# First attention pass of all chunks with one 512-wide exponential, and tiles of their own for the last chunk's second pass, in a decoder layer on one core

## The diff under test

In the first pass of chunks 0 to 6, VectorE subtracts the row maxima of 8 heads in place behind its maximum (mx), ScalarE takes the exponential of all 512 columns in one instruction in the same bank (e1, part 0), VectorE sums it by heads (the new unit s0), ScalarE squares it in place (e1, part 1) and VectorE sums the squares (sq). Before, ScalarE negated and scaled the maxima and took eight 64-wide exponentials, each with a bias and an accumulated sum. The last chunk's first pass keeps its form. The last chunk's second pass gets tiles of its own: probabilities, their transposition, the normalised output and its transposition in hbf, the memory of the mixer's scan tile hb, and the small tiles (den_l, bnst_l, mv_l, sdev_l, gate_l, gmax_l) in proj; it gets semaphores of its own as well, so its waits no longer count chunk 6's steps (before(7) is -1). The durations, PHASE and LOOK of the scheduler change too, so that the order of the units, and with it the banks, changes on every engine. Left out below are the same substitutions for the remaining uses.

```diff
@@ -119,7 +119,7 @@
     for c in range(CHUNKS):
         for t in range(TT):
             for hf in range(2):
-                got += [("sc1", c, t, hf), ("mx", c, t, hf)] + [("e1", c, t, hf, q) for q in range(2 if wide1(c) else 3)]
+                got += [("sc1", c, t, hf), ("mx", c, t, hf), ("e1", c, t, hf, 0)] + ([] if wide1(c) else [("s0", c, t, hf)]) + [("e1", c, t, hf, 1)]
                 got.append(("sq", c, t, hf))
         got.append(("ent", c))
         if c % 2:
@@ -135,6 +135,11 @@
 def wide2(c):
 
     return c >= CHUNKS - 2
+
+
+def before(c):
+
+    return c - 1 if c < CHUNKS - 1 else -1
 
 
 def norm2(c, w):
...
@@ -316,13 +321,15 @@
     elif kind == "sc1":
         part(PE, TURN, ("query", c, last), ("kv", b), ("value", 0, BATCH - 1), takes=(u,))
     elif kind == "mx":
-        part(DVE, 2 * EV if wide1(c) else EV, ("sc1", *key))
+        part(DVE, 2 * EV, ("sc1", *key))
     elif kind == "e1" and wide1(c):
         part(ACT_, EV, ("mx", *u[1:4]), ("sq", c, i - 2, u[3]), ("w3", c, FB // FG - 1, last))
+    elif kind == "s0":
+        part(DVE, EV, ("e1", *key, 0), ("ent", c - 1))
     elif kind == "e1":
-        part(ACT_, 1.35 if u[4] < 2 else EV, ("mx", *u[1:4]), ("ent", c - 1))
+        part(ACT_, EV, ("mx", *u[1:4]) if u[4] == 0 else ("s0", *u[1:4]))
     elif kind == "sq":
-        part(DVE, 2 * EV if wide1(c) else EV, ("e1", *key, 1 if wide1(c) else 2), gives=(("sc1", *key),))
+        part(DVE, 2 * EV if wide1(c) else EV, ("e1", *key, 1), gives=(("sc1", *key),))
     elif kind == "ent":
         part(DVE, 1.4, ("sq", c, last, 1))
     elif kind == "mean":
@@ -343,18 +350,20 @@
     elif kind == "dn":
         part(DVE, EV, ("e2", *key, 0))
     elif kind == "e2":
-        part(ACT_, EV if wide2(c) else 1.54, ("sh", *u[1:4]), ("dn", c, i - 1, u[3]) if i else ("dn", c - 1, last, u[3]), ("sc2", *u[1:4]), ("flip", c, i - 1, u[3]) if i else ("lora", c - 1) if c < CHUNKS - 1 else ("flip", c - 1, last, u[3]), ("val", c, i - 2) if i > 1 else ("val", c - 1, TT - 2 + i),
+        old = before(c)
+        part(ACT_, EV if wide2(c) else 1.54, ("sh", *u[1:4]), ("dn", c, i - 1, u[3]) if i else ("dn", old, last, u[3]), ("sc2", *u[1:4]),
+             ("flip", c, i - 1, u[3]) if i else ("lora", old), ("val", c, i - 2) if i > 1 else ("val", old, TT - 2 + i),
              gives=(("sc2", *u[1:4]),) if u[4] or wide2(c) else ())
     elif kind == "flip":
         part(PE, 0.65, ("e2", *key, 0 if wide2(c) else 1), takes=(u,))
-        part(ACT_, EV, mine(), ("val", c, i - 1) if i else ("val", c - 1, last), gives=(u,))
+        part(ACT_, EV, mine(), ("val", c, i - 1) if i else ("val", before(c), last), gives=(u,))
     elif kind == "val":
         part(PE, 1.87, ("flip", c, i, 0), ("flip", c, i, 1), takes=(u,))
     elif kind == "on":
-        part(DVE, 0.95, ("val", *key), ("dn", *key, 0), ("dn", *key, 1), ("fl2", c, i - 1) if i else ("fl2", c - 1, last), gives=(("val", *key),))
+        part(DVE, 0.95, ("val", *key), ("dn", *key, 0), ("dn", *key, 1), ("fl2", c, i - 1) if i else ("fl2", before(c), last), gives=(("val", *key),))
     elif kind == "fl2":
         part(PE, 0.65, ("on", *key), takes=(u,))
-        part(ACT_, EV, mine(), ("wo", c, i - 1) if i else ("wo", c - 1, last), gives=(u,))
+        part(ACT_, EV, mine(), ("wo", c, i - 1) if i else ("wo", before(c), last), gives=(u,))
     elif kind == "wo":
         part(PE, 4 * MM, ("fl2", *key), takes=(u,))
     elif kind == "woa":
@@ -384,7 +393,7 @@
 
 RING_F, DENSE_BANKS = (0, 1, 2, 3), (4, 5, 6, 7)
 WORK = {"w": 176.0, "x": 176.0, "s": 103.0, "y": 304.0}
-PHASE = {'w': (8.174, 8.185, 8.174, 8.185, 8.091, 8.416, 8.405, 8.164), 'y': (5.554, 5.027, 6.069, 5.235, 5.99, 5.027, 6.917, 5.231), 's': (7.437, 6.983, 7.688, 6.974, 7.587, 6.72, 6.484, 6.829), 'x': (8.713, 8.394, 8.925, 8.582, 8.439, 8.453, 9.268, 6.582)}
+PHASE = {'w': (7.343, 8.07, 7.343, 8.07, 6.472, 8.301, 7.574, 7.538), 'y': (5.554, 5.027, 6.179, 5.235, 5.99, 5.027, 6.126, 4.493), 's': (7.437, 6.673, 7.688, 6.817, 7.745, 6.563, 6.484, 6.672), 'x': (8.121, 8.37, 8.333, 8.558, 7.847, 8.436, 8.439, 6.485)}
 
 
 def y_weights():
@@ -538,7 +547,7 @@
     return streams["m"], begun, {u: v[0] for u, v in done.items()}, order, taken
 
 
-LOOK = {'w': 0.08, 'm': 0.247, 'l': 0.167, 'x': 0, 'y': 0.259, 's': 0.355}
+LOOK = {'w': 0, 'm': 0.228, 'l': 0.115, 'x': 0, 'y': 0.282, 's': 0.34}
 MIXER, BEGUN, DONE, ORDER, DENSE_TAKES = schedule()
 
 
@@ -739,18 +748,46 @@
         acc = hbf[:, 1032:2568].rearrange("p (r l) -> p r l", r=3)
         th = hbf[:, 2568:3592].rearrange("p (r l) -> p r l", r=2)
         ht = bc[:, :, :, :].rearrange("p a b l -> p (a b l)")[:, 0:2048].rearrange("p (t d) -> p t d", t=TT)
-        eb = xw[:, 0:1024].rearrange("p (h k) -> p h k", h=HEADS)
-        at = xw[:, 1024:2048]
-        on = xw[:, 2048:2560]
-        oT = xw[:, 2560:3072]
+
+        def pass_of(c):
+
+            return hbf if c == CHUNKS - 1 else xw
+
+        def eb_of(c):
+            return pass_of(c)[:, 0:1024].rearrange("p (h k) -> p h k", h=HEADS)
+
+        def at_of(c):
+            return pass_of(c)[:, 1024:2048]
+
+        def on_of(c):
+            return pass_of(c)[:, 2048:2560]
+
+        def oT_of(c):
+            return pass_of(c)[:, 2560:3072]
 
         def gh_of(c):
 
-            g = hm[:, 0] if c == CHUNKS - 2 else xw[:, 0:512]
+            g = hm[:, 0] if c == CHUNKS - 2 else pass_of(c)[:, 0:512]
             return g.rearrange("p (t c) -> p t c", t=TT)
 
         def ghT_of(c):
-            return hm[:, 1] if c == CHUNKS - 2 else xw[:, 512:1024]
+            return hm[:, 1] if c == CHUNKS - 2 else pass_of(c)[:, 512:1024]
+
+        def small(at, *dims):
+
+            n = dims[0] * dims[1] * dims[2]
+            return proj[:, at:at + n].rearrange("p (a b c) -> p a b c", a=dims[0], b=dims[1])
+
+        den_l, bnst_l, mv_l, sdev_l = small(0, 2, 2, HEADS), small(64, 1, TT, 6), small(88, 1, TT, 2), small(96, 1, 3, TT)
+        gate_l, gmax_l = small(108, 3, TT, EXPERTS), proj[:, 204:208]
+
+        def den_of(c):
+            return den_l if c == CHUNKS - 1 else den
+
+        def norm_of(x, c):
+
+            return (bnst_l[:, 0], mv_l[:, 0], sdev_l[:, 0]) if x and c == CHUNKS - 1 else (bnst[:, x], mv[:, x], sdev[:, x])
+
         dgo = dtu[:, 0].rearrange("p (t q) -> p t q", t=TT)
         zt = spt[:, 1]
         dgz = hm[:, FG - 1, 0:256].rearrange("p (r q) -> p r q", r=2)
...
@@ -801,6 +838,18 @@
             bank, n = USE[key]
             eng.wait_ge(full[bank], n + 1)
             return ps[:, bank]
+
+        def of_chunk(c, all_but_last, last):
+
+            return (last, 0) if c == CHUNKS - 1 else (all_but_last, c)
+
+        def at_count(eng, c, sems, per_chunk, n):
+            sem_, chunks = of_chunk(c, *sems)
+            eng.wait_ge(sem_, per_chunk * chunks + n)
+
+        xl_var, xl_sd, xl_rstd, xl_done = ((s.xl_var, s.xl_var_last), (s.xl_sd, s.xl_sd_last), (s.xl_rstd, s.xl_rstd_last),
+                                           (s.xl_done, s.xl_done_last))
+        gl_ready, ge_ready = (s.gl_ready, s.gl_last), (s.ge_ready, s.ge_last)
 
         def shifted(c):
 
...
@@ -1296,21 +1347,14 @@
                                 emptied(act, ("sc1", c, (n - FG) // 2, n % 2))
                             A_(hm[:, n % FG], ps[:, USE[key][0]], ACT.Exp, scale=DK ** -0.5).then_inc(s.e1_ready, 1)
                         else:
-                            act.wait_ge(s.e1_ready, n + 1)
+                            act.wait_ge(s.e1_ready, 2 * c * TT + n + 1)
                             A_(ps[:, USE[key][0]], hm[:, n % FG], ACT.Square).then_inc(s.sq_ready, 1)
                         continue
                     if q == 0:
                         act.wait_ge(s.mx_ready, 2 * (c * TT + i) + hf + 1)
-                        if i == 0 and hf == 0:
-                            at_least(act, s.ent_done, c)
-                        ch.link(A_(nm1[:, hf], mxs[:, T, 8 * hf:8 * hf + 8], ACT.Copy, scale=-DK ** -0.5))
-                    if q < 2:
-                        for h in range(4 * q, 4 * q + 4):
-                            hh = 8 * hf + h
-                            ins = A_(bank[:, h], bank[:, h], ACT.Exp, bias=nm1[:, hf, h:h + 1],
-                                     scale=DK ** -0.5, accum_out=se[:, 0, i, hh:hh + 1])
-                        ch.link(ins)
+                        A_(ps[:, USE[key][0]], ps[:, USE[key][0]], ACT.Exp, scale=DK ** -0.5).then_inc(s.e1_ready, 1)
                     else:
+                        act.wait_ge(s.s0_ready, 2 * (c * TT + i) + hf + 1)
                         A_(ps[:, USE[key][0]], ps[:, USE[key][0]], ACT.Square).then_inc(s.sq_ready, 1)
                 elif kind == "mlp":
                     bank = ps[:, USE[("mlp", c)][0]]
@@ -1337,36 +1381,34 @@
                     if q == 0 and hf == 0:
                         if i >= 2:
                             emptied(act, ("val", c, i - 2))
-                        elif c:
```

(112 more changed lines are left out.)

13 lines of the change are left out of this document (7 added, 6 removed).

## What the kernel has to compute

```python
h = x + mamba(rmsnorm(x))                 # 1024 channels, 16 states, scan over 1024 positions
f = h + (silu(xn @ w1.T) * (xn @ w2.T)) @ w3.T          # xn = rmsnorm(h)
x = layernorm(x + f)
# cross-attention, query = x, key = value = ctx
qk = einsum('bhqd,bhkd->bhqk', Q, K)
scores = qk / sqrt(dk)
mean_sim = scores.mean(axis=(-2, -1))
max_sim = scores.max(axis=-1).mean(axis=-1)
probs = softmax(scores, axis=-1)
entropy_proxy = var(probs, axis=-1, ddof=1).mean(axis=-1)
t = exp(clip(mlp(stack([mean_sim, max_sim, entropy_proxy]))))     # one per batch and head
attn = softmax(qk / (2.0 * t), axis=-1)
x = layernorm(x + einsum('bhqk,bhkd->bhqd', attn, V) @ Wo.T + bo)
# experts
gate = softmax(x @ R.T), kept for the top 2 of 8 and normalised
x = layernorm(x + x @ W.T + b + sum_e gate_e * (x @ A_e.T) @ B_e.T)
```

## Where the time went without the edit

| | |
|---|---|
| time, median of 3 runs | 4081.62 us (4079.95 to 4093.83) |
| the profiled execution's own time | 4095.55 us |
| its span | 4093.8 us |
| TensorE (PE) busy | 3452.0 us, 84% |
| VectorE (DVE) busy | 2681.9 us, 66% |
| ScalarE (ACT) busy | 2100.1 us, 51% |
| GpSimd (POOL) busy | 2481.4 us, 61% |
| chain that ended last | PE 49%, issue 18%, DVE 15%, POOL 10%, ACT 7% |

### One profiled run, no edit

How to read it: one execution, slowest core, us unless ns; L and a number is a source line. 1 busy time by engine, 2 the same in 40 slices (tenths; PEclk the granted TensorE clock), 3 DMA queues, 4 the chain that set the end, 5 groups by cost and what they waited for, 6 DMA issues and landing times.

```text
span 4093.8 us, 34623 instructions
## 1 busy us (share of the span) xinstructions
PE 3452.0 (84%) x9252; PEld 1643.2 (40%) x9252; DVE 2681.9 (66%) x3343; ACT 2100.1 (51%) x4810; POOL 2481.4 (61%) x1101
## 2 busy tenths in 40 slices
PE   7667898689858998999958898999958889899677
PEld 3223343334333334543424335543424334454344
DVE  4884788568756887258874898257884787721332
ACT  5543645564556456545566457454556556530322
POOL 2885599649964996038972998127991886600000
PEclk9889999799979998999979998999978889999888
DMA  4433354335433442235532543234431443312000
GB/s 170 140 123 103 124 167 152 108 119 170 150 102 122 160 149 89 83 104 169 163 115 89 158 163 125 77 96 148 158 126 62 149 140 111 124 67 77 31 1 21
DMA packets 220829, 481.26 MB, mean 118 GB/s; under 512 B 31836, under 2 KB 32220, under 8 KB 220380
## 3 DMA queue, kind: packets, MB, share of 16 engines
q1 hardware_dynamic: 220636, 479.04, 35.9%
HBM read 468.98 MB, written 9.96 MB: 117 GB/s over the span
## 4 chain that ended last, share of the span: by engine, by line
PE 49%; issue 18%; DVE 15%; POOL 10%; ACT 7%; DMA 0%; SPq 0%; POOLq 0%; DVEq 0%; ACTq 0%
PE ps L1673 26%; DVE hb L1436 8%; PE ps L1760 8%; POOL hb L1067 6%; PE ps L1720 6%; PE ps L1777 4%; POOL hb L1057 3%; DVE ps L1456 1%; PE ps L1812 1%; ACT xw L1351 1%; DVE hb L1443 1%; ACT ps L1121 1%; PE ps L1893 1%; PE ps L1880 1%; PE ps L1847 1%
## 5 line engine op out<-in xcount | busy, mean ns | idle before, releaser
L1067 POOL TENSOR_TENSOR hb<-hb,bc 128x1024 f32<-128x1024 f32 x512 | 1228.2, 2401 | 106.7 <-issue 55.5
L1057 POOL TENSOR_TENSOR hb<-dtu,bc 128x1024 f32<-128x1024 f32 x481 | 1132.9, 2357 | 177.5 <-PE ps L1777 72.2
L1121 ACT ACTIVATE ps<-dt,a_neg 128x512 f32<-128x512 f32 x1024 | 694.6, 691 | 778.0 <-DVE hb L1436 775.9
L1673 PE MATMUL ps<-fT,wden 128*128 128x512 f32 x2304 | 1031.1, 600 | 27.8 <-DVE res L1507 7.0
L1673 PEld LDWEIGHTS ps<-fT,wden 128*128 128x128 f32 x2304 | 438.6, 192 | 589.5 <-issue 582.5
L1436 DVE TENSOR_TENSOR_SCAN hb<-ps,state,hb 128x512 f32<-128x512 f32 x512 | 626.6, 1266 | 23.9 <-POOL hb L1057 14.9
L1436 DVE TENSOR_TENSOR_SCAN hb<-ps,hb 128x512 f32<-128x512 f32 x512 | 593.6, 1204 | 13.5 <-POOL hb L1057 9.8
L1760 PE MATMUL ps<-wden,hm 128*128 128x512 f32 x1024 | 492.6, 630 | 86.6 <-DVE res L1507 62.8
L1673 PE MATMUL ps<-xnT,wmix 128*128 128x512 f32 x1024 | 470.3, 610 | 87.0 <-DVE se L1547 56.7
L1777 PE MATMUL ps<-hb,ident 128*128 128x512 f32 x704 | 388.4, 658 | 122.1 <-POOL hb L1067 122.0
L1082 POOL TENSOR_TENSOR dtu<-dt,u 128x1024 f32<-128x1024 f32 x32 | 75.5, 2358 | 541.8 <-issue 470.3
(11 more groups left out here) (218 smaller groups left out, 4097.0 us busy)
## 6 DMA issues: line engine op xcount, KB each, us to landing
bc<-bc_dram SPq DMA_DIRECT2D x1024, 256.0 KB, 3.6
wden<-in_w SPq DMA_DIRECT2D x192, 512.0 KB, 3.6
wmix<-in_w_mix SPq DMA_DIRECT2D x96, 512.0 KB, 3.5
watt<-in_w_qof SPq DMA_DIRECT2D x26, 512.0 KB, 4.4
xm<-in_x SPq DMA_DIRECT2D x8, 1024.0 KB, 5.4
res<-in_x SPq DMA_DIRECT2D x8, 1024.0 KB, 7.0
wden<-in_w_qof SPq DMA_DIRECT2D x16, 512.0 KB, 3.6
out<-res SPq DMA_DIRECT2D x8, 1024.0 KB, 4.3
```

The source lines that it names most:

```text
L1057: TTn(hb[:, k % 4], dtu[:, :, :], bc[:, 0, k % 3].unsqueeze(1).broadcast_to([P, 2, CH]), ALU.mult).then_inc(s.s1_ready, 1)
L1067: TTn(hb[:, k % 4], hb[:, k % 4], bc[:, 1, k % 3].unsqueeze(1).broadcast_to([P, 2, CH]), ALU.mult).then_inc(s.s3_done, 1)
L1121: A_(dst, dt[:, p % 2, jj], ACT.Exp, scale=a_neg[:, j, n:n + 1]).then_inc(full_of(key), 1)
L1673: ins = M(dst, a, b, start=start and n == 0, stop=stop and n == len(pairs) - 1)
```

## Forecast, written ahead of the run

The prediction took TensorE as the fullest engine during the scans, idling largely for a bank the first attention pass holds, plus idle time in the tail. It summed 4082 - 12 - 20 + 3 = 4053 us, range 4010 to 4100.

## Timing with the edit

The edit hardly moved the run time (-0.43%).

The changed kernel takes 4074.37 us (median of 20 runs, 4066.51 to 4083.14) against 4093.34 us of the kernel before in the same sessions (20 runs, 4079.95 to 4104.64): ratio 0.9957, 95% interval 0.9948 to 0.9967. It is faster by 0.43%, 18 to 19 us. The forecast was 4053 us, 0.7% under the 4082 us shown ahead of it, with a chance of 0.62 for faster.

The account below looks back on a forecast made before the run.

Parts of the forecast that it names:

- The first term: First attention pass: each half holds its PSUM bank 0.5 to 1 us less, taking 12 us off TensorE's 129 us idle.
- strongest rival: Mixer scans: VectorE's 78 us of added work delays them in full, the tail gives 20, time 4140 us; slower 0.14.
- ScalarE's relief: First pass: about 187 us leave ScalarE; all but the shorter bank holding is off the path, as ScalarE is half idle.
- The second term: Tail, last 194 us: own tiles let the second passes of chunks 6 and 7 fill each other's gaps, about 20 us off.
- The third term: Late halves of chunk 6 move from ScalarE to an already loaded VectorE, worth 3 us back.

## Afterwards

### Why the prediction was wrong

The main cause of the measured gain is the stretch behind the last temperature, where chunks 6 and 7 make their second passes: it went from 189.0 to 152.1 us, 36.9 us less, while all that comes ahead of it ended 20.0 us later. 36.9 - 20.0 = 16.9 us is the difference of the two spans. Of the 37 us, 20 come with the last chunk's own tiles and 16 with the new keys for the order of the two passes: the kernel with only these two parts of the change took 4060.1 us, 33 less than before. The exponential of 512 columns brought nothing: with the new order kept and the old narrow exponentials in it the kernel took 4073.2 us (ratio 0.9951), with the wide ones, the whole change, 4074.4 us (0.9957).

The forecast had the sum of three terms, 12 us off ahead of the tail, 20 us off in the tail and 3 us back, 29 us in all. They were counted from 4082 us, the median of three executions of the kernel before; beside the changed kernel it took 4093 us, so 12 of the 21 us between forecast and measured time are the base. The range of 4010 to 4100 us held the time, in part by luck. The forecast had 9 us off ahead of the tail, where 20 us came on, and 20 us off in the tail, where 37 went. Its first two terms were off by 32 and 17 us in opposite directions, and so 19 us measured look near to 29 foretold.

**The first term had the wrong sign, because a total was read as if it were made of equal pieces.** TensorE idled 129 us before instructions that wait for the first pass's last reduction, and the prediction took a tenth of that off, 12 us, because each half of the first pass (8 heads of 128 rows) would hold its PSUM bank a little less long. That step failed: no part of the wait went. The waits of the trace before show what that total consists of (us in total, times, longest):

```profile
PE ps L1812 <- DVE se L1547: 72.4, 8, 23.1
...
PE ps L1673 <- DVE se L1547: 56.7, 2, 30.6
```

and of the trace after:

```profile
PE ps L1864 <- DVE se L1594: 138.8, 12, 22.6
```

Ten waits of 13 us on average, up to 30.6 us, are not 56 holding times, which the forecast put at about 7 us each. They are places where the fixed order has a long wait in it. The longest one ends so in the trace before (start us, us):

```profile
3030.92 0.66 DVE L1547 TENSOR_REDUCE se<-ps 128x8 f32<-128x512 f32 x1
...
3031.72 6.12 PE L1673 MATMUL ps<-xnT,wmix 128*128 128x512 f32 x8 [30.58 <-DVE se L1547]
```

VectorE was busy for 27.9 of the 29.8 us up to that reduction, with twelve of the mixer's scans among others, and did not wait for ScalarE's square when it came to it: the reduction stood late in VectorE's own order. With the old narrow exponentials put into the new order, TensorE's wait was 138.3 us in 12 waits, and with the wide ones but no subtraction 135.8 us in 12, against 138.8 with the whole change: the length of a half's chain does not set these waits, the order does.

**The new order cost 16 us ahead of the tail.** With the order of the changed kernel and the first pass's work of before, the last temperature came 15.9 us late. Of that, 13.6 us are in the stretch between the mixer's `out` and the end of the last MLP, where TensorE is full; 24 more matmuls of chunk 6's MLP stood there, worth 66.21 - 55.59 = 10.6 us in the traces of the changed kernel and of the kernel before. The stretch ahead of it has these 24 less and was no shorter (3606.7 against 3604.8 us). The prediction said that the reordering made its first term the least certain, and gave the reordering no size.

**The wide form is worth nothing at a fixed order, since its two halves cancel.** In the changed kernel's order the narrow work took 0.9951 of the time before and the wide work 0.9957, intervals overlapping. Taking away the subtraction alone, 56 x 0.70 = 39 us of VectorE and no work of any other engine, gave 0.9918 and brought the last temperature 14.9 us forward. So the prediction's strongest rival, that VectorE's added work delays the scans in full, was right in kind and not in size: 15 us come from 39 us of it. ScalarE's relief gives it back. The same kernel without the subtraction, beside the narrow exponentials in the same order, had 37 us more of busy VectorE and 114 us less of busy ScalarE, and took 4059.7 us against 4073.2: the relief is worth about 13 us at least. The prediction had put all of that relief but the shorter holding time off the path, since ScalarE is half idle; this step failed too. What the sum of the new exponentials costs by itself was not measured. The whole form then costs 1 us by the medians and 4 us by the last temperature in the two traces, both within the spread of one kernel's executions (4067 to 4089 us with the narrow form).

**The second term had the right cause, its size by luck, and left out that the two passes' order had changed as well.** It said that tiles of their own let the second passes of chunks 6 and 7 fill each other's gaps, for 20 us. With the tiles alone the stretch behind the last temperature fell from 188.98 to 168.71 us, 20.3 us. With the tiles and only the new keys for chunks 6 and 7's second passes it fell to 152.86 us. The 43 us of idle time in the last 194 us were taken as the whole pool, with 15 to 20 us of it fixed; but busy time fell too, so that with the tiles alone only 11.6 of the 20.3 us were idle time and 8.7 were busy time that the forecast had not priced. With the shared tiles TensorE's output projections waited for the transposed output, and ran longer. Lines of TensorE's groups in the stretch, before and with the whole change (mean ns after the comma):

```profile
L1673 PE MATMUL ps<-watt,xw 128*128 128x512 f32 x64 | 33.3, 669 | 8.4 <-ACT xw L1365 8.4
```

```profile
L1722 PE MATMUL ps<-watt,xw 128*128 128x512 f32 x32 | 14.5, 597 | 0.3 <-ACT xw L1407 0.3
L1722 PE MATMUL ps<-watt,hb 128*128 128x512 f32 x32 | 14.5, 596 | 0.2 <-ACT hb L1407 0.2
```

The waits of the 64 output projections fall from 8.4 to 0.5 us, and each runs in 597 instead of 669 ns. The stretch's 568 matmuls took 149.6 us before and 136.0 after, 13.6 us of the 36.9; the other 23.3 us are idle time. The granted clock of the stretch rose from 0.86 to 0.92 of 2.4 GHz, which by itself gives, as an estimate, 149.6 x (1 - 0.86 / 0.92) = 9.8 of the 13.6 us. By the Trainium skill, "TensorE: Matmul & The Clock Gate", section "What's actually happening", the clock has only two states, 1.2 and 2.4 GHz; by that a mean of 0.86 is a mix of the two. The trace agrees: its window from 3880 to 3900 us before, in which TensorE worked 1.32 us, has 0.50.

```profile
3880.00:3900.00 20.00, 1.32 (x34) 1.15 (x34) 12.68 (x26) 5.17 (x9) 0.00 (x0) 0.50 0.00 0
```

**ScalarE's relief was mis-sized, from records that overlap.** The forecast priced a half's eight narrow exponentials at 8 x (286 + 204) = 3.92 us, so that 187 us would leave ScalarE. The timeline of ScalarE before shows that each accumulator read, and all but one of the next exponentials, begins before the record ahead of it has ended (start us, us):

```profile
3850.85 0.29 ACT L1310 ACTIVATE ps<-ps,nm 128x64 f32<-128x64 f32 x1
3851.06 0.19 ACT L1310 ACTIVATION_READ_ACCUMULATOR ps<-ps,nm 128x1 f32 x1
3851.15 0.28 ACT L1310 ACTIVATE ps<-ps,nm 128x64 f32<-128x64 f32 x1
...
3853.06 0.29 ACT L1310 ACTIVATE ps<-ps,nm 128x64 f32<-128x64 f32 x1
3853.25 0.21 ACT L1310 ACTIVATION_READ_ACCUMULATOR ps<-ps,nm 128x1 f32 x1
```

The eight take 3853.46 - 3850.85 = 2.6 us. ScalarE's busy time fell by 120 us, as that says: with 0.2 us for the scaled maxima, which go too, and 0.6 us for the wide exponential, 56 x (2.6 + 0.2 - 0.6) = 123 us. A half's chain on ScalarE is thus 2.2 us shorter and not 3.3, and on VectorE 1.4 us longer with one more handoff to ScalarE and back; little was left of the shorter holding time that the first term rested on.

**The third term**, 3 us back for late halves of chunk 6 that move from ScalarE to VectorE, did not show: the stretch from the end of the last MLP to the last temperature went from 76.6 to 74.2 us.

**Why the wide form is so sensitive to the keys.** Put into the kernel before with its keys kept, it was 3.5% slower (4236 us); with the tiles as well, 3.1%. Between the mixer's `out` and the end of the last MLP there were 1078 matmuls for 590: the second passes of chunks 4 and 5 had not run beside the mixer, because the last statistics that they wait for came 130 us later (3415 to 3425 us for 3285 to 3295). By the program, a unit's key is its chunk's phase plus its stream's share of the work so far, and that work is summed from the estimated durations; the wide form changes them, so the same keys rank other units first. The scheduler's own estimate shows it without a run: by it the last unit ends at 4235 us for the wide form with the old keys, against 4079 us for the kernel before. It is no forecast of small differences: for the changed kernel it gives 4096 us, 17 more than before, where 19 less were measured. But it has the last temperature 44 us later there (3938 against 3893 us), the way that the trace has it, 20 us later. The new keys took 142 us off again (4216 to 4074 us), 16 of them in the tail; with them the wide form is level with the narrow one and not ahead.

### What to carry to other kernels

Where a program fixes the order of work from estimates, a change of one duration is a change of the order everywhere; put the old work into the new order before calling the new work good, since here the order moved the time of the same work by 3% (4216 to 4074 us) and the new work in one order moved it by nothing. Work that is exchanged between two engines can come out at zero with both engines on the path; leaving out one piece of it (39 us, worth 15) shows that. Split a wait's total into its count and its longest before taking a share of it. For the end of a kernel, cut the trace at the last point that all remaining work waits for, and take the work ahead and behind it as two sums: here 20 us lost and 37 us won looked like one small gain, and the run that kept only the winning parts had 33 us.

### What the runs showed of the hardware

- An exponential of 64 columns with an accumulated sum costs ScalarE 2.6 / 8 = 0.33 us in a row of eight, though its two records are 286 and 204 ns long; one of 512 columns takes 586 ns. So eight narrow ones cost 4.4 times the wide one. The Trainium skill, "VectorE: DVE Perf Modes", section "The TRN2 errata", gives a ScalarE instruction from PSUM to SBUF a fixed 172 cycles at 1.2 GHz beside what its columns take, so many small ones pay that part many times. The trace, here from PSUM to PSUM, agrees: by these figures 512 columns take, as an estimate, 570 ns, and the traces have 582 to 586 ns.
- VectorE's 512-wide subtraction and reductions in PSUM took 0.68 to 0.70 us each. At 67% busy over the span VectorE looked free, and yet 39 us less work on it were worth 15 us; ScalarE at 51% looked freer, and 114 us less of it were worth about 13 us at least.
- The same 568 matmuls took 149.6 us at a mean granted clock of 0.86 and 136.0 us at 0.92, with the units around them interleaved more closely.
